# Maxima packed into two rows, PV in pairs, and the maximum pass on row groups of 32

### What is the reference?

```python
# x: (4, 512, 128); 16 heads of 8; mod from silu(c) @ wmod gives sa, ca, ga, sb, cb, gb
h = layernorm(x) * (1 + ca) + sa
q, k, v = split_heads(h @ Wq + bq), split_heads(h @ Wk + bk), split_heads(h @ Wv + bv)
att = einsum('bhtd,bhsd->bhts', q, k) / sqrt(8)
att = softmax(where(causal, att, -inf))
o = einsum('bhts,bhsd->bhtd', att, v)            # -> (4, 512, 128)
x = x + ga * (norm(o @ Wo + bo) * gamma + beta)
h = layernorm(x) * (1 + cb) + sb
# mixture of 8 experts, the best 2 for each row: gelu(h @ w1[e] + b1[e]) @ w2[e] + b2[e]
x = x + gb * (norm(sum of the two, weighted) * ln_g + ln_b)
```

### What was edited?

The maxima of all four heads are packed in the rows 126 and 127 of qx, which two transfers fill instead of eight; the k of the last head has its ones there. Fills use only the 32 rows of their own head (30 for the last), placed on that row group. PV runs two steps at a time, after the units 3 and 7, instead of one step after 1, 3, 5 and 7. In the last group of a batch the steps of the second layer norm stand one to three units later on each engine. The tails in memory, which stay constant, are written by six transfers instead of three.

```diff
-    MAX_ROW = 3 * DH
+    TAIL = 3 * DH
+    MAX_ROW = P - 2
...
             def max_rows(g):
                 sp.wait_ge(max_lo, g + 1)
-                for j in range(4):
-                    for half in range(2):
-                        at = HEAD * j + MAX_ROW + half
-                        sp.dma_start(qx[at:at + 1, g % RING, j, :].bitcast(F32).rearrange("o (t p) -> o t p", p=P),
-                                     max_out[TT * j:TT * (j + 1), g % 2, half, :].bitcast(F32)).then_inc(max_saved[g % 2], 16)
+                for half in range(2):
+                    at = MAX_ROW + half
+                    sp.dma_start(qx[at:at + 1, g % RING, :, :].bitcast(F32).rearrange("o j (t p) -> o (j t) p", p=P),
+                                 max_out[:, g % 2, half, :].bitcast(F32)).then_inc(max_saved[g % 2], 16)
...
+            for j in range(4):
+                n = HEAD - TAIL - (2 if j == 3 else 0)
+                sp.dma_start(tail_k[:, j, TAIL:TAIL + n, :], tails[0:many // 4, 1:2, :].to_broadcast([many // 4, n, T])).then_inc(tails_saved, 16)
...
# POOL
-                        if q == 3 and n == 0:
+                        if q == 3 and n == 1:
                             inv_sqrt(r_var, vare_e, rstd_e, r_rstd, e)
-                        if q == 3 and n == 3:
+                        if q == 3 and n == 4:
                             h2_rows_of(e)
...
# PE, in fill
+                at = slice(HEAD * head, min(HEAD * (head + 1), MAX_ROW))
                 for tile, col in parts:
-                    mm = pe.matmul(X[:, f % 3, col:col + P * (tile + 1)], qx[:, r, head, tile * P:(tile + 1) * P], kx[:, r, 0:P * (tile + 1)],
-                                   start=True, stop=True, skip_group_check=True)
+                    mm = pe.matmul(X[:, f % 3, col:col + P * (tile + 1)], qx[at, r, head, tile * P:(tile + 1) * P],
+                                   kx[at, r, 0:P * (tile + 1)], start=True, stop=True,
+                                   tile_position=(HEAD * head, 0), skip_group_check=True)
...
-                    if e >= 0 and u == 4:
+                    if e >= 0 and u == 7:
                         end_turn_x(e, *((max_lo, g + 2) if g + 1 < G else (y_norm, TT * (e + 1))))
-                    if e >= 0 and u == 7:
+                    if e >= 0 and u == 9:
                         end_logits(e)
...
-                    if g > 0 and u % 2 == 1 and u < 9:
+                    if g > 0 and u in (3, 7):
+                        values(g - 1, u // 2 - 1)
                         values(g - 1, u // 2)
...
# ACT
-                        if q == 3 and u == 3:
+                        if q == 3 and u == 6:
                             r_normalise(e)
-                        if q == 3 and u == 5:
+                        if q == 3 and u == 8:
                             end_h2(e)
...
# DVE
-                        if q == 3 and u == 1:
+                        if q == 3 and u == 3:
                             r_stats(e)
-                        if q == 3 and u == 2:
+                        if q == 3 and u == 5:
                             shift_of(mv_e, rstd_e, shift_e, r_rstd, r_shift, e)
-                        if q == 3 and u == 8:
+                        if q == 3 and u == 9:
                             add_logits(e)
```

More of the change, by code:

```diff
@@ L298, in _ @@
             load_x(0)
-            sp.wait_ge(rows_set, 3)
+            sp.wait_ge(rows_set, 4)
             sp.dma_start(rows_a[COL_C:NA, :], c).then_inc(rows_in, 16)
@@ L313, in _ @@
             sp.wait_ge(tails_set, 2)
-            tail_k = k_rows.rearrange("b h r t -> (b h) r t")
+            tail_k = k_rows.rearrange("b (q j) r t -> (b q) j r t", j=4)
             tail_q = q_rows.rearrange("b h r t -> (b h) r t")
             many = (B - 1) * H
-            sp.dma_start(tail_k[:, MAX_ROW:MAX_ROW + 2, :], tails[:, 0:1, :].to_broadcast([many, 2, T])).then_inc(tails_saved, 16)
-            sp.dma_start(tail_k[:, MAX_ROW + 2:HEAD, :], tails[:, 1:2, :].to_broadcast([many, 6, T])).then_inc(tails_saved, 16)
-            sp.dma_start(tail_q[:, MAX_ROW:HEAD, :], tails[:, 1:2, :].to_broadcast([many, 8, T])).then_inc(tails_saved, 16)
+            for j in range(4):
+                n = HEAD - TAIL - (2 if j == 3 else 0)
+                sp.dma_start(tail_k[:, j, TAIL:TAIL + n, :], tails[0:many // 4, 1:2, :].to_broadcast([many // 4, n, T])).then_inc(tails_saved, 16)
+            sp.dma_start(tail_k[:, 3, HEAD - 2:HEAD, :], tails[0:many // 4, 0:1, :].to_broadcast([many // 4, 2, T])).then_inc(tails_saved, 16)
+            sp.dma_start(tail_q[:, TAIL:HEAD, :], tails[:, 1:2, :].to_broadcast([many, HEAD - TAIL, T])).then_inc(tails_saved, 16)
             for dst, src in ((gam_all, gamma), (bet_all, beta), (lng_all, ln_g), (lnb_all, ln_b)):
@@ L375, in _ @@
                     if g % QUADS == 1:
-                        sp.wait_ge(tails_saved, 48)
+                        sp.wait_ge(tails_saved, 96)
                         sp.wait_ge(qk_saved, 96 * (b + 1))
@@ L409, in _ @@
             pool.memset(rows_a[:], 0.0).then_inc(rows_set, 1)
-            pool.memset(rows_k[:].rearrange("q (j r i) -> q j r i", j=4, i=DH)[:, :, 3, 0:2], 1.0).then_inc(rows_set, 1)
-            pool.memset(rows_k[:].rearrange("q (j r i) -> q j r i", j=4, i=DH)[:, :, 3, 2:DH], 0.0).then_inc(rows_set, 1)
+            tail_of = rows_k[:].rearrange("q (j r i) -> q j r i", j=4, i=DH)
+            pool.memset(tail_of[:, 0:3, 3, :], 0.0).then_inc(rows_set, 1)
+            pool.memset(tail_of[:, 3, 3, 0:DH - 2], 0.0).then_inc(rows_set, 1)
+            pool.memset(tail_of[:, 3, 3, DH - 2:DH], 1.0).then_inc(rows_set, 1)
             pool.wait_ge(ident_set, 1)
@@ L694, in scores @@
                 if u == 0:
-                    pe.wait_ge(max_saved[g % 2], 128 * (g // 2 + 1))
+                    pe.wait_ge(max_saved[g % 2], 32 * (g // 2 + 1))
                     if g == 0:
@@ L950, in k_high @@
                 if b == 1:
-                    act.wait_ge(tails_saved, 48)
+                    act.wait_ge(tails_saved, 96)
                 act.activation(k_out[:, 0, :], M[:], ACT.Identity, bias=cols[:, COL_BK:COL_BK + 1]).then_inc(k_hi, 1)
@@ L1165, in max_split @@
                 if g >= 2:
-                    dve.wait_ge(max_saved[g % 2], 128 * (g // 2))
+                    dve.wait_ge(max_saved[g % 2], 32 * (g // 2))
                 turned = M[0:NMAX, 0:P]
```

### What did one profiled run look like?

The page is one execution under the profiler, slowest core; times in us unless marked ns, Lnnn a source line. Parts: engine busy times, 40 slices in busy tenths (PEclk is TensorE's granted clock), DMA queues, the critical chain, the costliest instruction groups (busy, mean ns, idle before and its releaser), DMA issues.

```text
span 457.7 us, 7410 instructions
## 1 busy us (share of the span) xinstructions
PE 316.0 (69%) x2023; PEld 219.4 (48%) x2023; DVE 238.8 (52%) x958; ACT 199.1 (43%) x451; POOL 201.2 (44%) x265
## 2 busy tenths in 40 slices
PE   0567787979898798987888685213986888877000
PEld 0334553654554555545554244202976777766000
DVE  3348765775768467666663103485453434332472
ACT  1314454654556565565536531210642434433341
POOL 9500045542315423154223440323688777776042
PEclk9999898997999699997999756555998999999555
DMA  2711343110566316110200000000111121121611
GB/s 82 176 52 42 87 154 96 40 36 22 185 180 202 82 49 207 50 47 8 66 3 3 0 23 0 24 1 17 51 38 45 51 52 54 53 54 40 189 46 47
DMA packets 29469, 30.39 MB, mean 66 GB/s; under 512 B 4327, under 2 KB 20246, under 8 KB 29430
## 3 DMA queue, kind: packets, MB, share of 16 engines
q1 hardware_dynamic: 26934, 24.82, 19.2%
q0 software_dynamic: 2496, 5.12, 4.2%
HBM read 17.66 MB, written 10.94 MB: 63 GB/s over the span
## 4 chain that ended last, share of the span: by engine, by line
PE 42%; DVE 15%; SPq 13%; issue 10%; POOL 10%; DMA 5%; ACT 4%; POOLq 0%; ACTq 0%; DVEq 0%
PE S L893 7%; PE S L701 7%; PE X L883 6%; PE O L718 6%; PE X L684 5%; SPq L329 5%; DVE junk L1159 3%; SPq L321 2%; POOL rstd_e L429 2%; PE M L728 2%; POOL y_rows L586 2%; POOL probs L581 2%; PE M L758 1%; SPq L353 1%; DMA probs<-h_rows,take_from 1%
## 5 line engine op out<-in xcount | busy, mean ns | idle before, releaser
L1159 DVE CUSTOM_DVE_ANT_0 junk<-X,mask 128x512 f32<-128x512 f32 (+3 forms) x256 | 114.0, 486 | 64.3 <-PE X L684 64.0
L1025 ACT ACTIVATE probs<-S 128x512 f32<-128x512 f32 x160 | 92.8, 599 | 73.1 <-PE S L701 72.9
L460 POOL TENSOR_SCALAR_AFFINE_SELECT probs<-probs 128x512 f32<-128x512 f32 (+1 forms) x80 | 43.5, 545 | 157.8 <-ACT probs L1025 157.8
L701 PE MATMUL S<-qx,kx 128*128 128x512 f32 (+3 forms) x256 | 86.1, 405 | 8.7 <-DMA qx<-max_out 8.7
L684 PE MATMUL X<-kx,qx 128*128 128x512 f32 (+3 forms) x256 | 76.1, 354 | 15.3 <-DVE maxes L1159 7.7
L1071 ACT ACTIVATE probs<-X,cols 128x128 f32<-128x128 f32 x156 | 44.5, 370 | 53.5 <-PE X L883 53.4
L701 PEld LDWEIGHTS S<-qx,kx 128*128 128x128 f32 x256 | 46.1, 211 | 43.9 <-ACT probs L1025 20.2
L684 PEld LDWEIGHTS X<-kx,qx 128*128 128x128 f32 x256 | 50.5, 207 | 27.1 <-DVE maxes L1159 16.0
L718 PE MATMUL O<-probs,v_pad 128*32 128x256 f32 (+3 forms) x512 | 53.4, 498 | 2.9 <-ACT o_spread L978 2.9
L893 PE MATMUL S<-w2s,probs 128*128 x312 | 44.8, 288 | 10.7 <-ACT probs L1071 6.7
L581 POOL DMA_INDIRECT probs<-h_rows,take_from x39 | 38.1, 978 | 25.4 <-DVE put_to L1380 13.8
(11 more groups left out here) (221 smaller groups left out, 379.9 us busy)
## 6 DMA issues: line engine op xcount, KB each, us to landing
kx<-k_rows SPq DMA_DIRECT2D x12, 256.0 KB, 2.7
qx<-q_rows SPq DMA_DIRECT2D x48, 64.0 KB, 2.5
q_rows<-q_out SPq DMA_DIRECT2D x9, 256.0 KB, 3.0
k_rows<-k_out SPq DMA_DIRECT2D x9, 256.0 KB, 3.7
qx<-max_out SPq DMA_DIRECT2D x128, 2.0 KB
w1s<-in_L_ffn_w SPq DMA_DIRECT2D x2, 1024.0 KB, 5.6
w2s<-in_L_ffn_w SPq DMA_DIRECT2D x4, 512.0 KB, 7.8
v_pad<-y_rows SPq DMA_DIRECT2D x8, 256.0 KB, 5.2
```

The source lines that it names most:

```text
L460: pool.affine_select(out=v, in_=v, compare_op=ALU.is_ge, fill=0.0, base=0, pattern=pattern, channel_multiplier=-1).then_inc(masked, 1)
L701: mm = pe.matmul(S[:, (NU * g + u) % 3, col:col + T - P * ch], kx[:, g % RING, ch * P:(ch + 1) * P], qx[:, g % RING, head, ch * P:T], star ...
L1025: act.activation(probs[:, g % 2, u * 512:(u + 1) * 512], S[:, (NU * g + u) % 3], ACT.Exp, scale=SCALE).then_inc(exps, 1)
L1159: dve.tensor_tensor_reduce(out=junk[:, k % 2, 0:width], in0=X[:, f % 3, col:col + width], in1=mask[:, T - width:T], scale=1.0, scalar=LOWE ...
```

### How long did it take before?

| what | value |
|---|---|
| median of 3 runs | 456.23 us (450.65 to 456.88) |
| profiled execution, its own time | 459.57 us |
| its span | 457.7 us |
| PE busy | 316.0 us, 69% |
| DVE busy | 238.8 us, 52% |
| POOL busy | 201.2 us, 44% |
| ACT busy | 199.1 us, 43% |
| chain that ended last | PE 42%, DVE 15%, SPq 13%, issue 10%, POOL 10% |
| PE busy from 165 to 200 us | 31.71 of 35 us, granted clock 1.00 |

### Faster or slower?

Slower: a run takes 11.9% more time than it did.

The change makes the kernel slower: 517.03 us in the median of 4 executions (508.78 to 526.53), against 455.69 us. The ratio is 1.119, with a 95% interval of 1.105 to 1.133; it is taken over the fast executions of each kernel alone, since one kernel has faster and slower ones, here at a granted clock of 0.79 (509 us) and of 0.73 (525 and 527 us). The profiled execution took 508.93 us.

What follows compares the result with a forecast made beforehand. PE was taken to lead the attention stretch (busy 316.0 us), its idle time being what the change could remove, beside SP's queue. The terms, 8 + 3 + 6 + 3 - 2 = 18 us off 456, gave 438 us, range 422 to 457.

Steps and rivals of the forecast that it cites:

- the maxima: Attention stretch: two issues of maximum rows instead of eight let waiting scores start up to 3.7 us sooner; 8 us off.
- the start: Start of the kernel, where the same maximum-row issues stand between two loads of q: 3 us off.
- the later slots of the second layer norm: PE's waits of 7.7 and 2.9 us before the turn of norm_r shrink by some 8 us; 6 us counted.
- PV in pairs: Attention stretch: halves changes between PV and the rest, whose weight loads wait 12.6 us on nothing visible; 3 us off.
- the changes between 32 and 128 rows: Fills on 32 rows among 128-row matmuls on PE: no direct gain, changes may cost about 2 us.
- the four gains: Maxima 8 us, start 3 us, later layer norm slots 6 us and PV in pairs 3 us, before the 2 us loss.
- The strongest way to the other side: Quarter-row matmuls lower PE's clock, or 192 fills pay 0.1 us twice, 38 us; near 475 us, slower by over 2%: 0.16.

### Why was the prediction wrong?

The forecast was 438 us, as a sum of 8 us for the maxima, 3 us in the start, 6 us for the later slots of the second layer norm and 3 us for PV in pairs, less 2 us for the changes between 32 and 128 rows. The measured time is 517 us. The main cause is what the last term priced: the fills (the q k^T matmuls of the maximum pass) on row groups of 32. Each of them changes the array's row groups twice, at 0.19 us a change, and with them PE spends far more of its time at half clock. With the fills alone put back on the whole array the kernel takes 434.45 us; with 32-row fills alone added to the old kernel it takes 522 us at best.

**The step that failed: "changes between 32 and 128 rows may cost about 2 us".** The term had no row behind it. Scores on 128 rows and fills on 32 alternate, so there are two changes for nearly every unit. The starts of successive matmuls of 512 columns and of their weight loads (PEld), in a stretch granted the full 2.4 GHz, with fills on the whole array:

```profile
165.37 0.39 PE L690 MATMUL X<-kx,qx 126*128 126x512 f32 x1
165.60 0.39 PE L708 MATMUL S<-qx,kx 128*128 128x512 f32 x1
165.84 0.39 PE L690 MATMUL X<-kx,qx 126*128 126x512 f32 x1
...
165.38 0.19 PEld L708 LDWEIGHTS S<-qx,kx 128*128 128x128 f32 x1
165.61 0.19 PEld L690 LDWEIGHTS X<-kx,qx 126*128 126x128 f32 x1
```

and in the changed kernel, also at a granted clock of 1.00:

```profile
148.16 0.49 PE L690 MATMUL X<-kx,qx 32*128 32x512 f32 x1
148.58 0.50 PE L708 MATMUL S<-qx,kx 128*128 128x512 f32 x1
149.01 0.49 PE L690 MATMUL X<-kx,qx 32*128 32x512 f32 x1
...
148.58 0.19 PEld L708 LDWEIGHTS S<-qx,kx 128*128 128x128 f32 x1 [0.24 <-issue]
149.01 0.18 PEld L690 LDWEIGHTS X<-kx,qx 32*128 32x128 f32 x1 [0.25 <-issue]
```

Starts lie 0.23 to 0.24 us apart on the whole array and 0.42 to 0.43 us apart with row groups: each change costs 0.19 us. That is about one weight load (190 ns in the median). On the whole array the load for the matmul at 165.84 us starts at 165.61 us, while the matmul before it runs; across a change the load for the matmul at 149.01 us starts at 149.01 us, after a gap of 0.25 us. At half clock the starts lie 0.42 to 0.43 us apart with fills on the whole array (151.40, 151.82 and 152.25 us) and 0.72 us apart with row groups:

```profile
195.67 0.79 PE L690 MATMUL X<-kx,qx 32*128 32x512 f32 x1
196.39 0.80 PE L708 MATMUL S<-qx,kx 128*128 128x512 f32 x1
197.12 0.79 PE L690 MATMUL X<-kx,qx 32*128 32x512 f32 x1
```

Estimated: 14 groups of heads with 10 units each and two changes a unit are 280 changes, or 53 us at 0.19 us each, if PE had no idle time to take them from; PE did have some. Measured with a short matmul of 2 columns ahead of each fill, once on the fill's row group and once on the whole array, the changes cost 34 us in the fastest executions (482.45 against 448.42 us, both at a clock of 0.88) and 42 us in the medians (492.47 against 450.15 us). So the term was put at 2 us and measures some 34 us at an equal clock. The Trainium skill says it in "TensorEngine Tiling (Array Packing)", Key Properties: "Changing tiling mode (not just tile) drains the TensorE". By that rule the two changes a unit each empty the array, and the trace agrees, with 0.43 in place of 0.24 us between starts.

**The rest goes with the granted clock.** From the profiled executions, 50 us to the end of the attention stretch: the changed kernel, then the one with its fills on the whole array, then the two with the short matmul, with and without the changes of row groups.

```profile
50.00:320.00 270.00, 254.63 (x1193) 132.78 (x1194) 142.73 (x629) 125.24 (x231) 81.53 (x130) 0.76 0.22 65
```

```profile
50.00:250.00 200.00, 174.90 (x1200) 113.59 (x1202) 134.48 (x617) 120.19 (x230) 83.31 (x131) 0.95 0.29 87
```

```profile
50.00:300.00 250.00, 240.16 (x1332) 149.97 (x1334) 142.53 (x620) 122.00 (x221) 77.75 (x124) 0.91 0.24 71
```

```profile
50.00:260.00 210.00, 189.43 (x1371) 136.55 (x1373) 138.61 (x625) 122.90 (x231) 82.07 (x131) 0.96 0.29 83
```

The clock has two levels, 1.2 and 2.4 GHz, so a mean of 0.76 over 270 us is about 130 us at 1.2 GHz (270 x 2 x 0.24); with whole-array fills it is 20 us, and with the short matmul 45 us with the changes and 17 us without. The changed kernel is 74 us above the one with whole-array fills (508.93 against 434.45 us). The changes account for 34 us of that by the pair with the short matmul, whose second member already pays for a weight load more, and for at most 53 us by the estimate above; the other 20 to 40 us go with the 110 us more at half clock. This split is an estimate: no run had the changes without their effect on the clock. How long the half clock lasts with PE busy differs. With whole-array fills, and then in the changed kernel:

```profile
148.00:152.00 4.00, 4.00 (x15) 3.51 (x16) 0.89 (x3) 1.70 (x4) 3.17 (x3) 0.50 0.40 128
154.00:156.00 2.00, 2.00 (x20) 0.86 (x13) 1.04 (x4) 0.16 (x2) 0.41 (x1) 1.00 0.04 8
```

```profile
186.00:202.00 16.00, 16.00 (x67) 8.35 (x66) 5.79 (x23) 8.14 (x17) 4.61 (x6) 0.50 0.13 35
...
199.30 3.17 PE L725 MATMUL O<-probs,v_pad 128*32 128x512 f32 x16
...
204.00:206.00 2.00, 2.00 (x10) 1.10 (x8) 1.01 (x7) 1.51 (x3) 0.29 (x1) 1.00 0.00 0
```

Both read as busy without a gap at half clock. On the whole array the clock was back by 154 us; with row groups it stayed at 0.50 for all of 16 us, and in the old kernel with 32-row fills for 210 us, of which PE was busy for 209.74. The Trainium skill, in "TensorE: Matmul & The Clock Gate", What's actually happening, gives 1.2 GHz for an idle and 2.4 GHz for a busy array. The kernel with whole-array fills agrees, with 1.00 from 154 to 156 us; with row groups the busy time of the profile does not bring the full clock, so the measurement decides.

What PE did before the clock rose is told by the trace. From 60 to 300 us the changed kernel goes from half to full clock 12 times, and 11 of these rises come within about a us of the end of a long pair of PV steps, 16 matmuls in a row with no fill and no score among them (here 199.30 to 202.47 us, 0.50 before and 1.00 after). In the old kernel with 32-row fills PV runs one step at a time; there the clock rose twice between 60 and 360 us, each time at the end of a PV step followed by eight matmuls of the modulation rows (90.94 to 94.03 us and 111.68 to 114.77 us). So PV in pairs may be what kept the changed kernel at 509 us where 32-row fills alone took 522 to 580 us; no run puts PV back by itself.

**The strongest way to the other side named the mechanism.** The prediction set beside its sum that fills on a quarter of the rows lower the clock, or that each of the 192 fills pays some 0.1 us twice, ending near 475 us. The price of a change was 0.19 us, and both effects came at once instead of one of them, so this too fell 42 us short. The chance of 0.16 for a slower kernel was small for a mechanism that was spelled out with a price of 38 us, while the sum took 2 us for it.

**The other terms held in their sum, not one by one.** With the row groups undone the kernel took 434.45 us, 22 us below the 456.39 us of the kernel before (17 us in the fastest executions); the four gains had been put at 20 us. That the sum is near is in part luck, as the start got worse and PV in pairs shows no gain of the kind that was counted. The clock may have a part in it too: in the profiled executions the kernel before was granted 0.90 over its attention stretch (50 to 268 us), some 44 us at half clock against 20 us.

- Maxima: PE's 8.7 us of waits for their landing are gone from the list, as forecast, with 32 issues in place of 128.
- Later slots of the second layer norm: up to the end of the attention groups PE waited 7.7 and 2.9 us ahead of the turn of the normalised rows; with the later slots and whole-array fills it waits 1.3 us. That is 9 us, and 6 had been counted. The 7.7 us had been read as the wait for the long path over POOL, DVE and ACT; the row puts them down to `max_out` on DVE, the maxima of the next fills, and only the 2.9 us to the normalised rows.
- PV in pairs: the weight loads of PV waited 12.6 us on nothing visible, 35 times; in pairs, with whole-array fills, it is 15.4 us, 45 times. No gain of this kind is to be seen; what pairs may do for the clock stands above.
- Start: forecast 3 us better, it is worse. The tails in memory now take six transfers in place of three, and with the four broadcasts behind them they hold SyncE until the first spread of q at 27.19 us, which was at 21.64 us. The first fill comes 6.0 us later (32.46 against 26.41 us). Ahead of its first scores, at 48.97 us, PE of the kernel before had waited only 0.20 us for the maximum rows; the first scores now come at 53.79 us with whole-array fills.

**What stays open.** Why the clock stays low is not shown. Fewer rows on the whole array hardly lower it (a mean of 88 rows a fill: 438.71 us, clock 0.87 to 0.89), though fewer than 66 rows were not run, and changes with nearly all columns on all rows lower it little (0.84 to 0.88, with 24 changes for each group of heads against 20). With 20 changes, fills on row groups of 64 gave 482.88 us at best and clocks of 0.77 to 0.84, and row groups of 32 gave 508.78 us at best and 0.73 to 0.79. So the number of changes alone does not set the clock, but whether it follows the rows at work or the time that the array spends between matmuls was not separated.

### What carries over to other kernels?

Use row groups only where matmuls of the same grouping follow each other: a single matmul on 32 rows between matmuls on 128 rows is two changes of 0.19 us and streams not one column less. (Several row groups at work at the same time were not run here.) Zero rows cost next to nothing in time on an array that is not shared: 126 rows, most of them zeros, took 434 us and a mean of 88 rows 439 us. When a kernel is held by PE, look at starts of successive matmuls and at the granted clock, not at the busy share: it rose from 69% to 75% here while the kernel lost 12%.

### What did the runs show of the hardware that was not expected?

- A weight load of 190 ns is hidden behind the matmul before it on the whole array (starts 0.24 us apart at 512 columns) and not across a change of row groups (0.43 us apart), at either clock (0.42 and 0.72 us at half clock).
- A PE that reads as busy can stay at half clock: with 32-row fills between 128-row scores it read as busy for 209.74 of 210 us and was granted 0.50 throughout. That kernel took 522 us in one execution (clock 0.74) and 579 to 580 us in three others (0.63 to 0.69).
- In the changed kernel 11 of 12 rises to the full clock came at about the end of 16 PV matmuls in a row, with no fill and no score among them.
